# Attention: K loaded by chunks as they are needed, and another order of the matmuls in one step

## What was changed

K is loaded in chunks of 512 keys for every group, two chunks of queries ahead of use, and no longer as one whole load of a group. The ones go from a small tile that VectorE sets into K by four DMAs, in place of GpSimd's writes, and the first two loads of Q are issued by ScalarE. Two DMAs place the rows of a chunk in place of four. In a step TensorE does the first two score matmuls, all of the maxima, the other two score matmuls, and then the values over all 512 queries at once. Before, it did half of the maxima, two score matmuls, the values over 256 queries, and the same again.

```diff
@@ -543,7 +543,7 @@
 
         def halves(s):
             pairs = [(m, p) for m in s.maxima for p in range(2)]
-            return pairs[:len(pairs) // 2], pairs[len(pairs) // 2:]
+            return pairs, []
 
         def plan():
 
@@ -608,12 +608,13 @@
             row_max = s.sb("row_max", [P, GROUP * TPC])
             rows_sb = s.sb("rows_sb", [GROUP * TPC, 2, P], F32R)
             recip = s.sb("recip", [P, 2, TPC, GROUP])
+            ones = s.sb("ones", [16, KP * T // 8], F32R)
             maxi = [s.ps(f"maxi{i}", [P, 2, CHUNK]) for i in range(2)]
             sT = [s.ps(f"sT{i}", [P, CHUNK]) for i in range(3)]
             o_acc = s.ps("o_acc", [P, CHUNK])
-            k_in = [s.sem(f"k_in{i}") for i in range(NCH + NGROUPS - 1)]
+            k_in = [[s.sem(f"k_in{i}_{c}") for c in range(NCH)] for i in range(2)]
             q_in, rows_in = [s.sem(f"q_in{i}") for i in range(NQ)], s.sem("rows_in")
-            ones_set, o_clear = s.sem("ones_set"), s.sem("o_clear")
+            ones_set, ones_in, o_clear = s.sem("ones_set"), s.sem("ones_in"), s.sem("o_clear")
             scores_ready, exp_done, pv_done = s.sem("scores_ready"), s.sem("exp_done"), s.sem("pv_done")
             filled, taken = s.sem("filled"), s.sem("taken")
             max_final, hi_done = s.sem("max_final"), s.sem("hi_done")
@@ -621,62 +622,68 @@
 
             with nc.Block() as block:
 
+                def load_k(eng, g, c):
+                    for half in range(2):
+                        for b, part in enumerate(K_PART):
+                            if MHA:
+                                src = k_dram[part].rearrange("(g p s d) t -> g s d p t", p=2, s=2, d=DH)[g, half]
+                            else:
+                                src = k_dram[part].rearrange("(g p d) t -> g d p t", p=1, d=DH)[g]
+                            row = half * 64 + b * DH
+                            eng.dma_start(K[row:row + DH, g % 2, :, c * CHUNK:(c + 1) * CHUNK].bitcast(F32),
+                                          src[:, :, c * CHUNK:(c + 1) * CHUNK]).then_inc(k_in[g % 2][c], 16)
+
+                def load_q(eng, n):
+                    g, c = chunks[n]
+                    for half in range(2):
+                        for b, part in enumerate(Q_PART):
+                            src = q_dram[part].rearrange("(g p s d) t -> g s d p t", p=2, s=2, d=DH)[g, half]
+                            row = half * 64 + b * DH
+                            eng.dma_start(Q[row:row + DH, n % NQ, :, :].bitcast(F32), src[:, :, c * CHUNK:(c + 1) * CHUNK]).then_inc(q_in[n % NQ], 16)
+
                 @block.sync
                 def _(sp):
-                    def load_k(g, start, count, arrived):
-                        for half in range(2):
-                            for b, part in enumerate(K_PART):
-                                if MHA:
-                                    src = k_dram[part].rearrange("(g p s d) t -> g s d p t", p=2, s=2, d=DH)[g, half]
-                                else:
-                                    src = k_dram[part].rearrange("(g p d) t -> g d p t", p=1, d=DH)[g]
-                                row = half * 64 + b * DH
-                                sp.dma_start(K[row:row + DH, g % 2, :, start:start + count].bitcast(F32),
-                                             src[:, :, start:start + count]).then_inc(arrived, 16)
-
-                    def load_q(n):
-                        g, c = chunks[n]
-                        for half in range(2):
-                            for b, part in enumerate(Q_PART):
-                                src = q_dram[part].rearrange("(g p s d) t -> g s d p t", p=2, s=2, d=DH)[g, half]
-                                row = half * 64 + b * DH
-                                sp.dma_start(Q[row:row + DH, n % NQ, :, :].bitcast(F32), src[:, :, c * CHUNK:(c + 1) * CHUNK]).then_inc(q_in[n % NQ], 16)
-
                     def place_rows(n, slot):
                         sp.wait_ge(taken, slot + 1)
-                        for half in range(2):
-                            for part in range(2):
-                                row = half * 64 + ROWS + part
-                                dst = Q[row:row + 1, n % NQ, :, :].rearrange("a p (j t) -> a (p j) t", j=TPC)
-                                sp.dma_start(dst.bitcast(F32), rows_sb[half * 8:half * 8 + 8, part, :].bitcast(F32)).then_inc(rows_in, 16)
-
-                    sp.wait_ge(ones_set, 2)
-                    for c in range(NCH):
-                        load_k(0, c * CHUNK, CHUNK, k_in[c])
-                        if c < NQ:
-                            load_q(c)
-                    load_k(1, 0, T, k_in[NCH])
+                        for part in range(2):
+                            row = ROWS + part
+                            dst = Q[row:row + 65:64, n % NQ, :, :].rearrange("a p (j t) -> a (p j) t", j=TPC)
+                            sp.dma_start(dst.bitcast(F32), rows_sb[:, part, :].bitcast(F32)).then_inc(rows_in, 16)
+
+                    def load(n):
+                        g, c = chunks[n]
+                        if n - NQ >= 0:
+                            sp.wait_ge(exp_done, GROUP * first_unit[n - NQ + 1])
+                        if g < NGROUPS - 1:
+                            if g >= 2:
+                                sp.wait_ge(exp_done, GROUP * first_unit[(g - 1) * NCH])
+                            load_k(sp, g, c)
+                        load_q(sp, n)
+
+                    load_k(sp, 0, 0)
+                    sp.wait_ge(ones_set, 1)
+                    for slot in range(2):
+                        for row in range(ROWS, ROWS_M):
+                            sp.dma_start(K[row:row + 65:64, slot, :, :].rearrange("a p (j t) -> a (p j) t", j=8 // KP).bitcast(F32),
+                                         ones[:, :].bitcast(F32)).then_inc(ones_in, 16)
+                    load_k(sp, 0, 1)
                     for s in steps:
                         if s.rows is not None:
                             place_rows(s.rows, s.rows_slot)
+                            if s.rows + 2 < N:
+                                load(s.rows + 2)
                         if s.unit is not None:
-                            n = score_units[s.unit][0]
-                            if s.unit == first_unit[n] + 1 and n >= 1:
-                                g, c = chunks[n]
-                                if n % NCH == 0 and g + 1 < NGROUPS:
-                                    sp.wait_ge(exp_done, GROUP * first_unit[n])
-                                    load_k(g + 1, 0, T, k_in[NCH + g])
-                                if n - 1 + NQ < N:
-                                    sp.wait_ge(exp_done, GROUP * first_unit[n])
-                                    load_q(n - 1 + NQ)
-
-                @block.gpsimd
-                def _(pool):
-                    for half in range(2):
-                        nc.gpsimd.memset(K[half * 64 + 32:half * 64 + 64, :, :, :].bitcast(F32), 1.0).then_inc(ones_set, 1)
+                            g, c = chunks[score_units[s.unit][0]]
+                            if g == NGROUPS - 2 and c and s.unit == first_unit[score_units[s.unit][0]] + 2:
+                                sp.wait_ge(exp_done, GROUP * first_unit[g * NCH])
+                                for there in range(c - 1, NCH if c == NCH - 2 else c):
+                                    if c < NCH - 1:
+                                        load_k(sp, g + 1, there)
 
                 @block.scalar
                 def _(act):
+                    load_q(act, 0)
+                    load_q(act, 1)
                     for s in steps:
                         if s.copied is not None:
                             n = s.copied
@@ -696,6 +703,7 @@
 
                 @block.vector
                 def _(dve):
+                    nc.vector.memset(ones[:, :].bitcast(F32), 1.0).then_inc(ones_set, 1)
                     nc.vector.memset(o_acc[:, :], 0.0).then_inc(o_clear, 1)
                     ring = 0
 
@@ -719,7 +727,7 @@
                             n = s.rows
                             dve.wait_ge(filled, ring + 1)
                             if n:
-                                dve.wait_ge(rows_in, n * 64)
+                                dve.wait_ge(rows_in, n * 32)
                             tile = maxi[ring % 2][0:GROUP * TPC, 0, 0:P]
                             nc.vector.tensor_copy(rows_sb[:, 0, :], tile).then_inc(hi_done, 1)
                             dve.wait_ge(hi_done, n + 1)
@@ -749,7 +757,8 @@
                             if m == first_unit[n] and p == 0:
                                 pe.wait_ge(q_in[n % NQ], (n // NQ + 1) * 16 * n_qdma)
                                 c = chunks[n][1]
-                                pe.wait_ge(k_in[c if g == 0 else NCH + g - 1], 16 * n_kdma)
+                                for k in range(c + 1) if g == NGROUPS - 1 else (c,):
```

(23 more changed lines are left out.)

## What the kernel has to compute

```python
x = L0_attn_X                                   # (1, 4096, 256)
h = _layernorm(x, axis=-1) * (1 + ca) + sa
x = x + ga * _L0_attn_ref(h, W_q, W_k, W_v, W_o)
h = _layernorm(x, axis=-1) * (1 + cb) + sb
x = x + gb * _L0_ffn_ref(h, ...)                # rmsnorm, attention, rmsnorm, mixture of 4 experts
...
scores = jnp.einsum('bhqd,bhkd->bhqk', Qr, Kr) * DH ** (-0.5)
scores = jnp.where(causal[None, None], neg, scores)
pattern = jax.nn.softmax(scores, axis=-1)
heads = jnp.einsum('bhqk,bhkd->bhqd', pattern, Vh)
```

## Baseline

| | |
|---|---|
| median of 3 runs | 4582.71 us (4582.24 to 4583.29) |
| the profiled execution's own time | 4584.04 us |
| its span in the profile | 4582.3 us |
| TensorE (PE) busy | 4230.0 us (92%) |
| VectorE (DVE) busy | 3214.1 us (70%) |
| ScalarE (ACT) busy | 2758.0 us (60%) |
| GpSimd (POOL) busy | 492.3 us (11%) |
| reductions of the maxima, DVE | 2580.1 us, 2304 of them |
| exponentials, ACT | 2327.5 us, 4608 of them |

### One profiled run, no edit

The page is one execution under the profiler, slowest core; times in us unless marked ns, Lnnn a source line. Parts: engine busy times, 40 slices in busy tenths (PEclk is TensorE's granted clock), DMA queues, the critical chain, the costliest instruction groups (busy, mean ns, idle before and its releaser), DMA issues. The chain is left out here.

```text
span 4582.3 us, 99730 instructions
## 1 busy us (share of the span) xinstructions
PE 4230.0 (92%) x41582; PEld 2384.6 (52%) x41582; DVE 3214.1 (70%) x3526; ACT 2758.0 (60%) x5362; POOL 492.3 (11%) x354
## 2 busy tenths in 40 slices
PE   6559998999999999585999999999999989999999
PEld 4423444444444444462444444444444478888887
DVE  6458997997999992474899899899999242222233
ACT  2214886887888887221488788788888733333322
POOL 4500000000000000250000000000000013333332
PEclk8857999999999999785699999999999979999999
DMA  4330002002000000432000100100000020000001
GB/s 151 109 68 8 9 9 39 12 6 40 12 9 9 5 6 2 164 122 53 8 9 9 26 12 6 29 10 9 9 5 6 5 59 13 11 13 11 17 26 44
DMA packets 85440, 133.79 MB, mean 29 GB/s; under 512 B 13665, under 2 KB 49377, under 8 KB 84194
## 3 DMA queue, kind: packets, MB, share of 16 engines
q1 hardware_dynamic: 85058, 128.26, 10.9%
HBM read 87.31 MB, written 39.85 MB: 28 GB/s over the span
## 5 line engine op out<-in xcount | busy, mean ns | idle before, releaser
L695 ACT ACTIVATE att_prob<-att_sT 128x512 f32<-128x512 f32 (+3 forms) x4608 | 2327.5, 560 | 891.1 <-PE att_sT L780 546.6
L708 DVE TENSOR_REDUCE att_part_max<-att_maxi 128x2 f32<-128x1024 f32 (+3 forms) x2304 | 2580.1, 1136 | 389.9 <-PE att_maxi L771 268.5
L809 PE MATMUL att_o_acc<-att_prob,store 128*17 128x256 f32 (+1 forms) x17408 | 1363.5, 387 | 12.4 <-issue 9.7
L757 PE MATMUL att_maxi<-att_K,att_Q 48*128 48x512 f32 (+3 forms) x4608 | 1157.2, 503 | 101.6 <-DMA att_Q<-q_dram 72.1
L794 PE MATMUL att_sT<-att_Q,att_K 50*128 50x512 f32 (+3 forms) x4608 | 982.0, 400 | 73.1 <-DMA att_Q<-att_rows_sb 71.7
L757 PEld LDWEIGHTS att_maxi<-att_K,att_Q 48*128 48x128 f32 x4608 | 451.9, 193 | 1022.3 <-issue 733.7
L794 PEld LDWEIGHTS att_sT<-att_Q,att_K 50*128 50x128 f32 x4608 | 632.0, 192 | 161.7 <-DMA att_Q<-att_rows_sb 72.7
L809 PEld LDWEIGHTS att_o_acc<-att_prob,store 128*17 128x17 f32 x17408 | 317.6, 98 | 441.8 <-issue 230.2
L1201 DVE TENSOR_TENSOR moe_h<-moe_gated,moe_ps 128x512 f32<-128x512 f32 x192 | 132.2, 689 | 571.9 <-ACT moe_gated L1164 571.0
L881 POOL COPY out_As<-tok_a 128x1024 f32 x16 | 16.5, 1040 | 3246.9 <-PEq L938 3216.1
L1164 ACT ACTIVATE moe_gated<-moe_ps 128x512 f32<-128x512 f32 x192 | 114.6, 597 | 396.7 <-PE moe_ps L1232 396.7
(11 more groups left out here) (134 smaller groups left out, 2853.4 us busy)
## 6 DMA issues: line engine op xcount, KB each, us to landing
att_Q<-q_dram SPq DMA_DIRECT2D x384, 64.0 KB, 2.4
q_dram<-qkv_parts SPq DMA_DIRECT2D x32, 512.0 KB, 3.2
att_K<-k_dram SPq DMA_DIRECT2D x18, 512.0 KB, 16.8
k_dram<-qkv_parts SPq DMA_DIRECT2D x16, 512.0 KB, 2.7
moe_raw<-w_all SPq DMA_DIRECT2D x24, 288.0 KB, 2.8
att_K<-k_dram SPq DMA_DIRECT2D x18, 256.0 KB, 9.2
qkv_xb<-x SPq DMA_DIRECT2D x8, 512.0 KB, 4.1
qkv_cos<-rope SPq DMA_DIRECT2D x8, 512.0 KB, 4.4
```

The source lines that it names most:

```text
L695: nc.scalar.activation(prob[:, u % NPROB, h, off:CHUNK], sT[q % 3][:, off:CHUNK], ACT.Exp, scale=DH ** -0.5).then_inc(exp_done, 1)
L708: nc.vector.reduce_max(part_max[n % 2][:, :, p, j, sb], tile[:, :, 0:width], AX.X).then_inc(taken, 1)
L757: mm = nc.tensor.matmul(maxi[ring % 2][:, half, 0:width], Q[rows, n % NQ, p, j * P:(j + 1) * P], K[rows, g % 2, p % KP, sb * CHUNK:sb * CH ...
L809: mm = nc.tensor.matmul(o_acc[32 * h:32 * h + DH + 1, a:b], V[:, kb, g * GROUP + h if MHA else g, :], prob[:, u % NPROB, h, a:b], start=u ...
```

## Timing with the edit

Slower: a run takes 7.4% more time than it did.

The changed kernel took 4926.29 us (median of 4 runs, 4908.9 to 4944.9) against 4583.0 us: ratio 1.0741, 95% interval 1.0695 to 1.0787. It is 343 us slower, where 4520 us had been forecast.

What follows compares the result with a forecast made beforehand. TensorE and VectorE were taken as equally tight in the bulk of both attentions, ScalarE with a little room. Loads at -130 us and order at +70 gave about -60 us: 4520 us, range 4430 to 4615.

Steps and rivals of the forecast that it cites:

- its last clause on the order: In the attentions' common steps, ScalarE's three score buffers should bridge the maxima; no time was added for it.
- The cost that the prediction did see: In the common step, the second pair waits for VectorE to finish the pair before: 2.50 to 2.57 us against 2.46.
- the sum: Over the whole kernel, -130 us from the loads and +70 from the step order, about -60 us.
- the earlier starts: At the attentions' starts, TensorE's waits for operands and rows shrink: about 68 us in the first, about 40 in the second.
- the missing stops: Where a later group's K is loaded whole, small loads remove most TensorE stops: perhaps 25 us over all groups.
- The values over 512 queries: In TensorE's step, the values done at once take about 1.0 us instead of twice 0.56.
- The two signs: Over the whole kernel, the loads gain about 130 us and the step order loses 40 to 110 us.

## Review

### Why the prediction was wrong

**The main cause.** The new order closes a loop through ScalarE. A step has one unit, that is four score matmuls, four exponentials and the product with the values. There are three score buffers for the four score matmuls, so the fourth waits until the unit's first exponential has emptied its buffer. In the traces TensorE's matmuls run in the order of the code, and the values over 512 queries stand behind that matmul. From the changed kernel's trace, one turn is: scores begin, 0.59 us to the start of the first exponential (1522.79 to 1523.38), about 0.52 for it (2.07 / 4), 0.13 until the fourth matmul's weights are loaded, 0.43 from there to the values, 0.98 for them until the next scores begin: 2.65 us, the step that was measured. Before, half of the values and of the maxima stood between any two pairs of scores, the buffer was free when TensorE came to it, and the step was 2.46 us. Shown by taking away either side: with each exponential cut to 128 columns the step fell to about 2.40 us and the time from 4926 to 4611 us, 315 of the 491 us that the order costs; with each reduction cut to half the step stayed at 2.65 us while VectorE idled 1.36 us in it. With nothing left out and the fourth score matmul moved behind the values, the third one took its place in the loop: the step was 2.59 us, and the time 4868 us. No run had a fourth score buffer, and the parts of the order (the maxima together, the values whole, the scores first) were not tried one by one.

**The step of the prediction that failed** is its last clause on the order: "ScalarE's three score buffers should bridge the maxima." That put the wait for ScalarE at nothing. It compared ScalarE's 2.25 us of work with a step of 2.46 us and found room. The room is an average; the loop counts latency: ScalarE works 2.07 us in a step of 2.65 and idles 0.59, and still it sets the step, because its first exponential begins late and TensorE's fourth matmul and all of the values hang on its end.

**The cost that the prediction did see was put in the wrong place.** It let the two pairs of maxima, filled together, starve VectorE and make the step 2.50 to 2.57 us. In a common step at full clock that does not bind: with short exponentials and otherwise the same order, six reductions took 7.19 us with no gap over 0.13 us, 2.40 us for a step. It does bind in the first chunks of each attention, where TensorE is at half clock (0.50, 1.2 GHz), a step has four reductions and the values last 1.84 us: VectorE waits about 2 us per step there. These chunks cost 93 us more than with the old order (51 in the first attention, 43 in the second), and shorter reductions gave 88 us back. The clock has a part in both numbers that was not taken apart: in the first attention, the first 10 us wholly at 1.00 began at 420 us in the changed kernel, at 360 us with the old order and at 330 us with the shorter reductions.

**The clock was not in the sum.** In the last chunks of an attention no maxima are left, and the step is scores, wait, values:

```profile
1862.29 0.50 PE L803 MATMUL att_sT<-att_Q,att_K 50*128 50x512 f32 x1 [0.50 <-ACT att_prob L702]
1862.72 1.05 PE L818 MATMUL att_o_acc<-att_prob,store 128*17 128x512 f32 x8
...
1870.26 0.73 PE L803 MATMUL att_sT<-att_Q,att_K 50*128 50x512 f32 x1 [0.52 <-ACT att_prob L702]
1870.92 1.91 PE L818 MATMUL att_o_acc<-att_prob,store 128*17 128x512 f32 x8
```

This is the timeline of TensorE in the changed kernel (1858:1880). After three such steps, each with 0.5 us of idle time, the same values take 1.84 us instead of 0.98. The granted clock over that point (stretch, its length, PE busy, PEld, DVE, ACT, POOL, granted clock, DMA share, GB/s):

```profile
1860.00:1870.00 10.00, 8.21 (x49) 2.33 (x47) 0.28 (x1) 7.76 (x16) 0.00 (x0) 1.00 0.01 2
1870.00:1880.00 10.00, 9.10 (x33) 2.25 (x33) 0.00 (x0) 5.83 (x12) 0.00 (x0) 0.52 0.00 1
1880.00:1890.00 10.00, 9.36 (x35) 2.37 (x27) 0.00 (x0) 4.16 (x8) 0.00 (x0) 0.50 0.01 2
```

It fell from 2.4 to 1.2 GHz and stayed there to the end of the attention: 145 us for the last four chunks instead of 98 with the old order, 130 instead of 89 in the second attention, 88 us together. With short exponentials the wait in these steps fell from 0.5 to 0.19 us, the clock stood at 1.00 through both tails, and the last four chunks took 92 us in each attention. What made the clock fall is not shown. It fell in the first attention's tail with the new loads and the old order too, where TensorE had no idle time over 0.22 us in the 10 us ahead, but there it rose again (same columns):

```profile
1690.00:1700.00 10.00, 10.00 (x64) 2.63 (x60) 0.00 (x0) 6.37 (x13) 0.00 (x0) 0.50 0.00 0
1720.00:1730.00 10.00, 9.68 (x102) 4.25 (x102) 0.68 (x2) 8.62 (x18) 0.00 (x0) 1.00 0.01 2
```

In the words of the Trainium skill (TensorE: Matmul & The Clock Gate, section Part 1: The HAM clock gate), "activity releases the throttle". The trace agrees in part only: the clock stayed at 0.50 in the tails where the steps had the wait, and rose again, or never fell, where they had less of it.

**What was right.** The loads: 130 us had been forecast for the earlier starts and the missing stops, and with the new loads and the old order the kernel took 4435 us, 148 less than before. By the stretches, the first attention's start up to the end of its first chunk gave 70 us (68 forecast), the way from the first attention's end to the second one's fourth chunk 46 (40 forecast), and the stretches between the fourth chunk and the last four, where the stops had been, 40 (25 forecast). The values over 512 queries: about 1.0 us had been forecast, 0.98 was measured. The two signs were right as well (loads a gain, order a loss); the loss was put at 40 to 110 us and is 491.

**Where the 491 us are**, by the stretches of the two kernels that differ in the order alone: 93 us in the first four chunks of the attentions, 88 in the last four, and 311 in between (152 and 158). Of these 311, the run with the exponentials cut to 128 columns gave back 210. The other 101 us stayed in that run. Part of them is in the units on the diagonal, where the masks of the first scores now stand behind all of the maxima: a group's first chunk, four such units, took 11.6 us in that run against 10.6 with the old order (12.5 to 15.1 in the changed kernel). What of it belongs to the masks, and what to the chunks' ends, was not taken apart.

Among the general rules, the Trainium skill (Perfetto Trace Analysis, section Optimization Strategy) says that the same gap repeating on the engine that should be saturated can mean that there is not enough buffer space for the next tile. The trace agrees: 0.41 us ahead of the weights of TensorE's fourth score matmul in the common steps, with three buffers for four scores. But the kernel before had the same three buffers, and its steps lasted 2.46 us. The order in which TensorE came to them made the difference.

### What to carry to other kernels

An engine with room on average can still set the pace: follow one buffer round its loop (filled, read, free, filled again) in the new order of instructions, add up the latencies, and see what stands behind the instruction that waits. Interleaving by halves looks like overhead, nearly twice as many matmuls for the same values (17408 against 9216), but it was part of the order with which three buffers were enough for four scores. A gain elsewhere in the same change can hide such a loss or be hidden by it; here 148 us of better loads were in a kernel that came out 343 us slower.

### What the runs showed of the hardware

In the attentions' tails TensorE's granted clock fell from 2.4 to 1.2 GHz in the changed kernel although TensorE's longest idle time in the 12 us ahead of the fall was 0.5 us, and these stretches took 88 us more than with the old order. The fall came after three steps with such a wait in the first attention (at about 1870 us); in the second one ten of them ran at 1.00 (3880 to 3906 us) before it came, at about 3917 us. So the number of such steps does not tell when it comes. The common steps have a wait for ScalarE too, with the maxima in the step beside it, and the clock stood at 1.00 there (1600 to 1640 us). And a busy line is no proof of work: the score matmuls' busy time rose by 554 us, from 982.0 to 1535.7, with the same matmuls; 468 of them lie in stretches with a mean clock of 0.98, the rest where the clock was lower.
